# Gated delta rule and expert layer: the slots of the delta phase written out in place of a loop

**Profiler page.** One profiled execution on the slowest core, in us unless ns is written; L12 is line 12 of the kernel. 1 busy time (PEld: TensorE's weight loads), 2 busy tenths in 40 slices (PEclk: granted clock), 3 DMA queues, 4 the chain that ended last, 5 costly groups with the idle time before them and its releaser, 6 DMA issues. The chain is left out here.

```text
span 4835.5 us, 149140 instructions
## 1 busy us (share of the span) xinstructions
PE 4715.9 (98%) x44460; PEld 3790.4 (78%) x44460; DVE 4143.1 (86%) x9904; ACT 3410.9 (71%) x10299; POOL 3139.2 (65%) x4494
## 2 busy tenths in 40 slices
PE   7899999999999999999999999999999999999797
PEld 7588888888888888888888888888888888888565
DVE  3788888888888888888888888888888889998576
ACT  4677777777777777777777777777777777777343
POOL 3566666666666666666666666666666666777465
PEclk9999999999999999999999999999999999999899
DMA  5101011111101111011110111011110111111010
GB/s 197 50 33 43 33 50 45 33 41 35 46 32 40 41 37 43 31 41 36 45 41 31 41 40 41 31 41 46 35 41 31 41 40 51 56 50 44 19 40 31
DMA packets 123104, 211.12 MB, mean 44 GB/s; under 512 B 13154, under 2 KB 78836, under 8 KB 122868
## 3 DMA queue, kind: packets, MB, share of 16 engines
q1 hardware_dynamic: 121668, 207.24, 12.6%
q10 hardware_dynamic: 1200, 0.92, 0.1%
HBM read 188.32 MB, written 19.79 MB: 43 GB/s over the span
## 5 line engine op out<-in xcount | busy, mean ns | idle before, releaser
L755 DVE SCALAR_TENSOR_TENSOR cv<-ps_a,wqkv,cv 128x511 f32<-128x511 f32 (+2 forms) x1536 | 1146.3, 746 | 184.1 <-ACT cv L748 164.5
L959 POOL TENSOR_TENSOR bm<-bat,mask 128x256 f16<-128x256 f32 x1536 | 1030.7, 692 | 0.0
L740 PE MATMUL ps_a<-xin,wqkv 128*128 128x512 f32 x2048 | 1002.6, 612 | 2.6 <-DVE bat L936 1.5
L1009 ACT ACTIVATE m<-b 128x256 f16<-128x256 f32 x1536 | 595.2, 388 | 381.0 <-PE b L1004 380.9
L1020 DVE TENSOR_TENSOR tt<-tt,b 128x256 f16<-128x256 f16 x1536 | 637.4, 415 | 118.4 <-PE b L1015 118.0
L748 ACT ACTIVATE cv<-ps_a,wqkv 128x512 f32<-128x512 f32 x512 | 351.8, 687 | 531.6 <-PE ps_a L740 531.4
L1062 ACT CAST tt<-bu 128x256 f16<-128x256 f32 x1536 | 575.4, 375 | 1.0 <-PE b L1015 0.4
L1194 PE MATMUL ps_a<-wout,yT 128*128 128x256 f32 x2048 | 546.7, 389 | 0.5 <-ACT yT L1188 0.5
L740 PEld LDWEIGHTS ps_a<-xin,wqkv 128*128 128x128 f32 x2048 | 350.0, 191 | 250.6 <-issue 250.6
L887 PE MATMUL ps_b<-wgate,xin 128*128 128x256 f32 x2048 | 494.9, 384 | 0.2 <-DVE vtok L910 0.2
L936 DVE SCALAR_TENSOR_TENSOR bat<-ps_a,w,dec 128x256 f32<-128x256 f32 x1024 | 435.4, 477 | 42.6 <-DVE w L807 24.7
(11 more groups left out here) (230 smaller groups left out, 12308.6 us busy)
## 6 DMA issues: line engine op xcount, KB each, us to landing
xin<-xT_scratch SPq DMA_DIRECT2D x128, 512.0 KB, 3.7
grow<-g_scratch SPq DMA_DIRECT2D x128, 512.0 KB, 4.4
gam<-g_scratch SPq DMA_DIRECT2D x256, 96.0 KB, 2.8
n_x<-in_x SPq DMA_DIRECT2D x16, 512.0 KB, 3.7
xT_scratch<-n_xT SPq DMA_DIRECT2D x16, 512.0 KB, 2.6
out_y<-e_yo SPq DMA_DIRECT2D x16, 512.0 KB, 2.7
gate_tok<-in_x SPq DMA_DIRECT2D x56, 128.0 KB, 2.7
wqkv<-in_w_qkv SPq DMA_DIRECT2D x32, 128.0 KB, 3.1
```

The lines of the kernel that those rows point to most:

```text
L740: ins = pe.matmul(ps[:], wqkv[:, k, j * P:(j + 1) * P], xin[p][:, k, :], start=k == 0, stop=k == KT - 1)
L755: s.done(dve.scalar_tensor_tensor(y[:, r:], ps[:, 0:T - r], tap[:, j, TAPS - 1 - r:TAPS - r], y[:, r:], ALU.mult, ALU.add), f"a_tap{j}{r}")
L959: s.done(pool.tensor_tensor(half_of(bm[:, l, units(g), :], l, 1), half_of(bt[:, units(g), :], l, 1), half_of(c["mask"][:, l, :].unsqueeze( ...
L1009: s.done(act.mul(half_of(m1[:, l, units(g), :], l, 0), half_bank(bank, l), -1.0), f"b_Me{l}{g}")
```

**Starting point.**

| what | us |
|---|---|
| median of 3 runs | 4831.82 (4830.18 to 4832.77) |
| the profiled execution | 4836.7 |
| its span, first to last instruction | 4835.5 |
| PE busy | 4715.9 |
| VectorE busy | 4143.1 |

**Task.**

```python
x = x + _layernorm(_L0_attn_ref(_layernorm(x), ...))
x = x + _layernorm(_L0_ffn_ref(_layernorm(x), ...))

# in _L0_attn_ref
q, k, v = silu(causal_conv(x @ w_q)), silu(causal_conv(x @ w_k)), silu(causal_conv(x @ w_v))
beta = jax.nn.sigmoid(x @ w_b) * 2.0
g = -jnp.exp(A_log) * jax.nn.softplus(x @ w_a + dt_bias)
q, k = _l2norm(q), _l2norm(k)
def step(S, inp):
    q_t, k_t, v_t, g_t, b_t = inp
    S = S * jnp.exp(g_t)[..., None, None]
    mem = jnp.einsum('bhk,bhkv->bhv', k_t, S)
    delta = (v_t - mem) * b_t[..., None]
    S = S + jnp.einsum('bhk,bhv->bhkv', k_t, delta)
    return (S, jnp.einsum('bhk,bhkv->bhv', q_t * scale, S))
y = rms(o) * norm_w * jax.nn.silu((x @ w_g).reshape(Bx, Tx, H, DV))
return y.reshape(Bx, Tx, VDIM) @ w_out
```

**Patch.**

`in_slots` issues every one of the 131 slots in Python, and FIRST goes. The steps, their order and their buffers stay. On the four compute engines every wait and address is now a constant; the program of PE grows from 4537 rows of the order to 14660, VectorE's from 3138 to 8214, ScalarE's from 2552 to 7790 and GpSimd's from 1522 to 4461. SP has 218 in both. Lines of the delta phase move up by 7.

```diff
-def in_slots(nc, n, lag, first, stop, engines, body):
-
-
-    for t in range(first):
-        body(t, t % 2)
-    end = first + (stop - first) // 2 * 2
-    with nc.Fori(first, end, 2, engines=engines) as t:
-        body(t, first % 2)
-        body(t + 1, (first + 1) % 2)
-    for t in range(end, n + lag):
+def in_slots(n, lag, body):
+
+
+    for t in range(n + lag):
         body(t, t % 2)
...
-FIRST = 24
...
-        in_slots(nc, NIT, LAGS, FIRST, ATTN_LAST + 4, COMPUTE, body)
+        in_slots(NIT, LAGS, body)
```

**Effect.** The kernel needs nearly the same time, 0.34% less.

| | before | written out |
|---|---|---|
| median of 9 runs, us | 4832.77 (4825.01 to 4841.64) | 4818.94 (4807.78 to 4823.07) |
| ratio, 95% interval | | 0.9966 (0.9956 to 0.9977) |
| the profiled execution, us | 4836.7 | 4819.43 |
| its span, us | 4835.5 | 4818.1 |

A forecast was written before the change was run, and what follows sets the result against it. PE was taken as the bound, held up in the loop by VectorE's late rr. Loop control and register steps gave 16.6 us, fetching nought: 4831.8 - 16.6 = 4815.2 us, range 4810 to 4822.

The forecast's parts named there:

- 16.6 us: Loop's slots: removing loop control and register arithmetic on four engines brings them to the written-out 33.685 us, saving 16.6 us.
- VectorE's late rr: Slot start: PE's L1100 waits for VectorE's rr (L1088), late by 0.27 us in the first slot, 0.17 in the second.
- 0.364 us an iteration: Loop's excess over written-out code per two slots, 0.182 us a slot, all placed at the slot's start where PE awaits rr.
- The floor: Written-out slots: PE has no idle time, so this change can't bring a slot below 33.685 us.
- early by 0.05 us: Written-out slot start: rr ends 0.20 us ahead of L1100, against a delay of about 0.15 when PE waits.
- Fetching: Straight code on PE's queue: about 267 more packets at 1.1 us each, bounds nought and 294 us, taken as nought.
- Only the branch (2): Loop's first slot: only its surplus over the second, 0.19 us, goes 46 times; 8.7 us, 4823.1 us; chance 0.03.
- Fetching that eats or outweighs the gain (3, 4): PE's instruction packets uncovered: one in six slots costs 16.9 us, 4832.1 (0.04); with 60 uncovered, 4881, slower (0.02).
- code that still loops (5): Compute engines: the change does not do what it says and some engine still loops; 4832 us; chance 0.01.
- The recording (1): Loop's small sequencer instructions: profiling them accounts for 4.9 us, so the gain is 11.7 us, time 4820.1; chance 0.11.
- The rule on branches: Loop's taken branches: each forces a fetch outside the window, 46 x 1.1 = 51 us, changed kernel 4781; 1 in 100.

The follow-up runs named there:

- the table that moves acc away: Step table with c_acc0 put behind c_y1 (acc after yy), against the looped kernel before: ratio 0.9985 with the loop, 0.9982 with all slots written out.
- the fixed address: Looped kernel before, but acc's tile has a constant address in the loop's slots (result not the layer's): 33.815 us a slot, single time 4833.51 us.
- the first move of acc: c_acc0 put behind c_R2, so rr comes right after kq, against the kernel before: 4847.63 us with the loop, 4846.83 us written out.
- The body of four: Looped kernel before with four slots in the loop's body instead of two: 5009.73 us; 4910.71 us with PE written out as well.

**Why the prediction was right.**

- **Size and place.** 16.6 us was forecast; the spans differ by 17.4, of which 16.7 are the loop's slots. The median fell by 13.8 us, to 4818.94 where 4815.2 was forecast; by the ratio, 0.9966, the gain is 16.4 us. The forecast held because the kernel had both forms in it, and the price was read from whole slots, not added up from instructions.
- **The mechanism.** That VectorE's late rr sets the loop's slot was shown by writing out VectorE alone and PE alone, and by the table that moves acc away. The prediction read all of the 0.364 us an iteration as that lateness. It does set the slot of the kernel before, but PE's own branch and register steps lie hidden under it, which the prediction missed: with VectorE alone written out 0.05 us a slot stay, and go only with PE's loop. The split, as 92 slots: 12.2 us for VectorE (33.867 - 33.734), of which the address of acc is some 4.8 by the fixed address, and 4.6 for PE, which can be had only after VectorE's. The sum came out all the same because it took whole slots, and the change removes both parts.
- **The floor.** That PE itself limits the written-out slot is borne out by 33.683 and 33.685 in two kernels. That rr is early by 0.05 us there was right as far as it went; the prediction did not see that rr then waits for PE in turn, and the expectations of the first move of acc, which rested on an earlier rr, failed on it.
- **Fetching.** 267 more packets of PE's were forecast, 264 came; the 196 of the other engines had no term. The cost was taken as nought. Two slots where the loop was are 0.1 us longer than the others, 0.2 us in all.
- **Rivals.** Only the branch (2) falls by the fixed address: the slot without a branch had an excess of its own. Fetching that eats or outweighs the gain (3, 4) did not come, nor did code that still loops (5). The recording (1) lost its ground, since the 4836.7 us of the profiled execution lie within the nine runs' 4825.01 to 4841.64, and with the first move of acc, which keeps the loop, the profiled execution is the shortest of six (4843.18 us). But the median's 13.8 us lie between the forecast's 16.6 and this rival's 11.7, and 11.7 lies within the ratio's interval too (11 to 21 us), so the times alone don't exclude it.
- **The rule on branches.** The 4781 us by the Trainium skill's rule did not come, for the reason given: the loop's slots had no fetches, as the body of two slots was kept. The body of four shows the rule at work, at some 8 us an iteration.

**What to carry to other kernels.**

Where a loop's code also stands written out beside it, count the length of a whole step in both; busy time was full in each here, and hid the difference. Ask which instruction of the loop's start the bound engine waits for: moved away from there, the loop cost 0.013 us a slot instead of 0.182 in this kernel, though the move itself cost 0.06, and writing out that one engine gave most of the gain. Before making a loop's body longer, see whether instruction packets appear while it runs, and look at the granted clock behind the branch: here the idle time brought PE a stretch at half clock as well.

**What had not been expected.**

A longer body was thought of as half-way to writing the slots out; it was the slowest kernel of all, 176 us behind the one of before.

Written-out code is not quite even on the engines that fetch it. VectorE in the changed kernel, at the same place of two neighbouring slots, then ScalarE in two others:

```profile
1014.68 1.27 DVE L929 SCALAR_TENSOR_TENSOR bat<-ps_a,w,dec 128x256 f32<-128x256 f32 x3 [0.54 <-DVE w L800]
...
1048.12 1.27 DVE L929 SCALAR_TENSOR_TENSOR bat<-ps_a,w,dec 128x256 f32<-128x256 f32 x3 [0.19 <-DVE w L800]
...
1038.26 0.69 ACT L741 ACTIVATE cv<-ps_a,wqkv 128x512 f32<-128x512 f32 x1 [0.65 <-PE ps_a L733]
...
1071.77 0.69 ACT L741 ACTIVATE cv<-ps_a,wqkv 128x512 f32<-128x512 f32 x1 [0.37 <-PE ps_a L733]
```

VectorE's 0.35 us more of idle time come back at that line every eighth slot. Both engines have slack for most of it. ScalarE's 0.28 us at 1038 us lie in one of the two longer slots, and a like case at 2538 us in the other; with PE and VectorE written out and ScalarE and GpSimd in the loop, no slot in this stretch is longer than 33.70 us. A border between blocks of code would look like VectorE's case. The numbers fit: VectorE and its sequencer have 896 instructions in eight slots, and writing out VectorE alone added 79 packets (190 against 111) for 90 more slots, some 128 instructions a packet, so that eight slots are seven packets and the border comes back at the same instruction. It is an estimate and not a test: no run here moved VectorE's code against the borders.
